# A parameter row copied to 128 partitions: the row's tile at full height, its load on another queue

## The edit

The tile par_row gets 128 partitions in place of one. GpSimd fills its first 700 columns with zeros and VectorE the other 912; ScalarE's queue waits for both and then loads the parameter row into partition 0, where before the row was loaded from SyncE's queue as its second transfer. The row of ones is gone: the stationary operand of step B is column 0 of the identity (a one on partition 0, zeros below) repeated 128 times, so each product has 128 rows on both sides, of which only the first adds to the sum.

```diff
-        par_row = sb("par_row", [1, NPAR])
-        one_row = sb("one_row", [1, P])
+        par_row = sb("par_row", [P, NPAR])
...
         def _(sp):
             sp.dma_start(xs[:, 1, 0], x_d[1, 0:P]).then_inc(l_x[1], 16)
-            sp.dma_start(par_row[:], par_d.unsqueeze(0)).then_inc(l_par, 16)
             sp.dma_start(wqkv[:], wqkv_d).then_inc(l_wqkv, 16)
...
+            pool.memset(par_row[:, 0:700], 0.0).then_inc(par_zeroed, 1)
             pool.memset(halfc[:, 0:8], -0.5)
...
             act.dma_start(consts[:], consts_d).then_inc(l_consts, 16)
             act.dma_start(xs[:, 0], x_d[0].rearrange("(t p) d -> p t d", p=P)).then_inc(l_x[0], 16)
+            act.wait_ge(par_zeroed, 2)
+            act.dma_start(par_row[0:1], par_d.unsqueeze(0)).then_inc(l_par, 16)
...
-            dve.memset(one_row[:], 1.0)
             dve.memset(warm[:], 0.0).then_inc(warm_ready, 1)
+            dve.memset(par_row[:, 700:], 0.0).then_inc(par_zeroed, 1)
...
-                    pe.matmul(out[:, 0:w], one_row[:], par_row[:, at:at + w], start=True, stop=True).then_inc(par_psum, 1)
+                    pe.matmul(out[:, 0:w], ident[:, 0:1].broadcast_to([P, P]), par_row[:, at:at + w], start=True, stop=True).then_inc(par_psum, 1)
```

More of the change, by code:

```diff
@@ L273, in build @@
         l_consts, l_x1_late, l_par, l_mask = (sem(n) for n in ("l_consts", "l_x1_late", "l_par", "l_mask"))
-        par_psum, par_ready = sem("par_psum"), sem("par_ready")
+        par_psum, par_ready, par_zeroed = sem("par_psum"), sem("par_ready"), sem("par_zeroed")
         l_wqkv, l_wo, l_init = (sem(n) for n in ("l_wqkv", "l_wo", "l_init"))
```

## What the kernel has to compute

```python
# x: (4, 256, 256) float32
x = x + 0.5 * ffn(layernorm(x))       # the first 256 tokens only: 16 experts, each 256 -> 176 -> 256,
                                      # all experts evaluated, weighted by the routing
x = x + attn(layernorm(x))            # qkv = x @ Wqkv.T; windowed attention, 16 heads of 16, beside a
                                      # fast-weight branch with 4 heads of 64; both added, then @ Wo.T
x = x + 0.5 * ffn(layernorm(x))
# Per-column parameters used inside attn:
aq, ak = rmsnorm(q, q_norm_w), rmsnorm(k, k_norm_w)
fq = silu(q) * qk_scale[:, 0] + qk_offset[:, 0]
fk = silu(k) * qk_scale[:, 1] + qk_offset[:, 1]
lr = softplus(x @ lr_w.T + lr_b + BASE_LR_INV)
ttt = rmsnorm(ttt, ttt_norm_w)
```

## The kernel as it stood

| what | before |
|---|---|
| median of three runs | 273.29 us (273.3, 273.29, 269.33) |
| the profiled execution's own time | 269.17 us |
| its span, from the first to the last recorded instruction | 267.4 us |
| TensorE busy | 260.6 us (97%) |
| VectorE / ScalarE / GpSimd busy | 201.4 / 135.0 / 144.3 us |
| mean granted TensorE clock | 0.994 |
| TensorE's share of the chain that ended last | 72% |
| DMA, 12.88 MB in all | nearly all of it in the first 32 us |

### Profiler output for the unedited kernel

The page is one execution under the profiler, slowest core; times in us unless marked ns, Lnnn a source line. Parts: engine busy times, 40 slices in busy tenths (PEclk is TensorE's granted clock), DMA queues, the critical chain, the costliest instruction groups (busy, mean ns, idle before and its releaser), DMA issues.

```text
span 267.4 us, 6810 instructions
## 1 busy us (share of the span) xinstructions
PE 260.6 (97%) x2498; PEld 216.4 (81%) x2498; DVE 201.4 (75%) x607; ACT 135.0 (50%) x411; POOL 144.3 (54%) x206
## 2 busy tenths in 40 slices
PE   8999899999999999999999999999999999999996
PEld 6599699896898888986678788887778787888985
DVE  3652759675999768767678899979897697899782
ACT  1472355657544485564856675254637557242310
POOL 8159636941794234971497166714981395431421
PEclk9799999999999999999999999999999999999999
DMA  7999600000000000000000000000000000000001
GB/s 269 417 422 356 246 4 0 4 0 2 0 4 22 0 4 0 23 0 2 0 2 1 4 0 22 1 2 0 2 4 1 2 0 22 0 4 2 0 22 59
DMA packets 5666, 12.88 MB, mean 48 GB/s; under 512 B 1665, under 2 KB 3841, under 8 KB 5634
## 3 DMA queue, kind: packets, MB, share of 16 engines
q1 hardware_dynamic: 5218, 12.08, 11.9%
q10 hardware_dynamic: 416, 0.37, 0.4%
HBM read 11.40 MB, written 1.05 MB: 47 GB/s over the span
## 4 chain that ended last, share of the span: by engine, by line
PE 72%; DVE 8%; ACT 4%; issue 4%; POOL 3%; DVEq 0%; ACTq 0%; POOLq 0%
PE GU L863 21%; PE DN L874 12%; PE XY L898 5%; PE PT L959 5%; PE PT L971 4%; PE SC L948 4%; PE SC L941 3%; PE XY L1044 3%; PE XY L900 2%; PE TR L995 2%; PE XY L1026 2%; PE XY L1050 1%; PE XY L1012 1%; PE TR L907 1%; ACT pS L568 1%
## 5 line engine op out<-in xcount | busy, mean ns | idle before, releaser
L863 PE MATMUL GU<-fxT,wff 128*128 128x128 f32 x640 | 79.1, 277 | 0.5 <-DVE fb L666 0.5
L863 PEld LDWEIGHTS GU<-fxT,wff 128*128 128x128 f32 x640 | 75.4, 192 | 4.0 <-issue 1.7
L410 POOL TENSOR_TENSOR fh<-fb,coefx 128x256 f32<-128x256 f32 x44 | 32.7, 753 | 29.6 <-DVE fb L666 19.9
L874 PE MATMUL DN<-wff,fh 128*128 128x256 f32 x176 | 44.7, 385 | 0.0
L874 PEld LDWEIGHTS DN<-wff,fh 128*128 128x128 f32 x176 | 31.0, 190 | 4.4 <-issue 1.0
L499 ACT ACTIVATE fth<-GU 128x256 f32<-128x256 f32 x40 | 15.4, 385 | 26.7 <-PE GU L863 26.6
L665 DVE SCALAR_TENSOR_TENSOR fb<-fth,GU 128x256 f32<-128x256 f32 x40 | 16.7, 417 | 13.6 <-ACT fth L499 12.7
L568 ACT ACTIVATE pS<-SC,nmax 128x128 f32<-128x128 f32 x64 | 18.3, 375 | 6.7 <-DVE nmax L740 6.7
L568 ACT ACTIVATE pS<-pS,nmax 128x128 f32<-128x128 f32 x64 | 20.3, 393 | 2.0 <-DVE nmax L730 2.0
L959 PE MATMUL PT<-consts,pS 128*128 128x128 f32 x128 | 19.7, 277 | 0.3 <-ACT oS L582 0.3
L666 DVE TENSOR_TENSOR fb<-fb,GU 128x256 f32<-128x256 f32 x40 | 16.8, 420 | 1.4
(11 more groups left out here) (161 smaller groups left out, 556.0 us busy)
## 6 DMA issues: line engine op xcount, KB each, us to landing
wff<-wff_dram SPq DMA_DIRECT2D x11, 768.0 KB, 10.3
out<-xs SPq DMA_DIRECT2D x8, 128.0 KB, 1.7
wqkv<-wqkv_dram SPq DMA_DIRECT2D x1, 780.0 KB, 4.6
xs<-x_dram SPq DMA_DIRECT2D x2, 256.0 KB, 10.7
xs<-x_dram SPq DMA_DIRECT2D x2, 128.0 KB, 4.4
xs<-x_dram ACTq DMA_DIRECT2D x1, 256.0 KB, 3.0
mask<-mask_dram SPq DMA_DIRECT2D x1, 256.0 KB, 13.3
wo<-wo_dram SPq DMA_DIRECT2D x1, 256.0 KB, 10.4
```

What stands on the lines that cost most here:

```text
L410: pool.tensor_tensor(heads(fh[:, m % 3], 2, P), heads(fb[:, m % 2], 2, P), coefx[:, t * P:(t + 1) * P].unsqueeze(1).broadcast_to([P, 2, P] ...
L863: mm = pe.matmul(gate_up(m)[:, (2 * g + a) * P:(2 * g + a + 1) * P], wff[:, 2 * i + a, (2 * g + k) * P:(2 * g + k + 1) * P], fxT[:, t, k * ...
L874: mm = pe.matmul(DN[:, 0:D], fh[:, m % 3, a * P:(a + 1) * P], wff[:, 2 * i + a, 2 * D:3 * D], start=(i == 0 and a == 0), stop=(i == NU - 1 ...
```

## Timing with the edit

The edit cost 0.82% of the run time.

| what | before | after |
|---|---|---|
| median of 20 runs | 273.30 us (269.24 to 274.01) | 273.42 us (271.40 to 273.79) |
| span of the profiled execution | 267.4 us | 271.7 us |
| the profiled execution's own time | 269.17 us | 273.46 us |
| TensorE busy | 260.6 us (97%) | 261.0 us (96%) |
| first expert unit starts | 13.04 us | 17.35 us |

The medians agree within 0.12 us, but not the runs. Those of before fall into three groups: 4 near 269.2 to 269.7 us, 3 near 270.8 to 270.9 us, 13 from 273.1 to 274.0 us. After the change the fastest of 20 takes 271.4 us. The ratio is 1.0082, interval 1.0050 to 1.0115; it leaves out runs more than 1.5% above the fastest of their kernel, which takes most of the upper group of before out, and so it says that the quick runs are gone.

What follows compares the result with a forecast made beforehand. TensorE, 97% busy, was taken as the bound: 1.7 us saved from the clock against products 0.3 us late gave 1.4 us less, 267.9 us beside the quickest run's 269.3 us. Predicted 268.0 us, range 266.8 to 272.0 us.

Steps and rivals of the forecast that it cites:

- the row lands at about 5.0 us and the products start 0.3 us late: Parameter row's load on ScalarE's queue: there at about 5.0 us, judged by an earlier load's 1.15 to 4.2 us; costs 0.3 us.
- The issue times: VectorE zeroes 912 columns in 0.95 us, ScalarE issues the row at about 2.0 us, GpSimd's first statistics move 0.6 us, within slack.
- No drop of the clock with full-height copies, worth 1.7 us: TensorE's half clock, about 7.9 to 11.3 us behind one-row products, would vanish with products 128 rows high: -1.7 us.
- That the zero-tile products ahead of the copies had kept the full clock: TensorE's 128-row zero-tile products before the one-row products were read as having kept granted clock 1.00.
- The 273 us runs of before as a longer stretch at half clock, which the change would end: Two runs at 273.3 us: if a longer half clock from the same cause, the change ends it; called the likeliest case.
- The strongest way to the other side: The 273.3 us mode has another cause and stays; row lands near 5.8 us, TensorE's gap keeps its clock low: 274.1 us.

## Review

### Why the prediction was wrong

**The main cause.** The change moved the parameter row's load out of SyncE's queue, so the projection weights behind it were issued 0.37 us sooner (1.15 us in place of 1.52 us) and their larger packets then shared the DMA engines with the loads of ScalarE's queue. The load of the first tokens (xs 0) on that queue, issued at the same time as before, was there at 8.11 us in place of 4.20 us, and the parameter row behind it at 8.4 us. TensorE idled 3.60 us, and its copies of the row then ran at half pace (3.71 us in place of 1.92 us). With the projection weights held back behind the zero fills of the row's tile, and nothing else altered, the changed kernel took 268.14 us in place of 273.42 us. The move of the load alone, without the height, took 276.61 us; the height alone, with the load in its old place, 268.48 us beside 272.97 us of before. So the change is a gain of about 1% and a loss of about 2% by the ratios (0.9897, interval 0.9852 to 0.9942, and 1.0213, interval 1.0091 to 1.0336).

**The step that failed: the row lands at about 5.0 us and the products start 0.3 us late.** The prediction took the 3.0 us of a load of the same queue in the trace before and kept it for the new order. That load had been served before the weights took the engines: in 2 to 4 us ScalarE's queue moved 0.37 MB in 416 packets, all it had. After the change it moved 0.15 MB in 182 packets beside 176 larger ones of SyncE's queue. The products started 3.69 us late (8.42 us in place of 4.73 us), not 0.3. The diff line that was read as a removal was also a move forward of all that stood behind it. This agrees with the Trainium skill, "DMA: Bandwidth & Descriptors", section "Queues, rings and completion order": each DMA engine takes turns between the queues that have work, packet by packet. From 3 to 7 us of the changed kernel the two queues moved 239 and 235 packets, and 0.24 MB against 1.36 MB. Equal turns were unequal bytes: 1.0 KB a packet against 5.8 KB.

**The issue times** were right: VectorE's fill of 912 columns took 0.82 us, which is what plain scaling of GpSimd's 1.38 us for 1,536 columns gives (the prediction put 0.95), ScalarE issued the row at 1.97 us (2.0), and GpSimd's first statistics moved from 4.64 to 5.26 us (0.6 us), which no run with an early row shows on TensorE's path.

**No drop of the clock with full-height copies, worth 1.7 us,** was right in kind where the row came in time: the first projection took 1.96 us with the height alone, 2.80 us before, and none of the 20 runs with full-height copies and early loads records a drop of note (mean granted clock 0.999 or 1.000, at most 269.13 us), where the quick runs of before read 0.994. The size was off. With the height alone the first expert unit came 0.65 us sooner than in the quick run of before (12.39 us against 13.04 us), since the copies took 2.79 us in place of 1.92 us: the clock rose only in their midst. With 22 zero products ahead it was up before the copies, and the way from the first copy to the first expert unit took 6.75 us, against 8.31 us before and 7.78 us with the height alone. That is 1.56 us less than before, near the 1.7 us.

**That the zero-tile products ahead of the copies had kept the full clock** was a misreading. The granted clock reads 1.00 there, but their durations contradict it. Products of before by tile (ns: least, median, most), the zero products and the first expert unit, same form:

```profile
L823 PE MATMUL DN<-warm x16: 274/421/579, 1.2 to 4.5; 128*128 128x128 f32 x16
...
L863 PE MATMUL GU<-fxT,wff x16: 273/275/275, 13.0 to 14.7; 128*128 128x128 f32 x16
```

421 ns against 275 ns: most of the zero products ran at 1.2 GHz, and the clock rose near their end. In the changed kernel it did not rise in them at all:

```profile
L824 PE MATMUL DN<-warm x16: 421/421/579, 1.0 to 4.4; 128*128 128x128 f32 x16
```

The Trainium skill, "TensorE: Matmul & The Clock Gate", section "Part 1: The HAM clock gate (the "warmup" mystery)", says that the throttled state is the default and that activity releases it; the trace agrees, as the products that come first are the slow ones. So the copies follow a slow start. Where full-height copies came without a gap, the clock rose in their midst; where 3.60 us of idleness lay ahead of them, they ran at half pace.

**The 273 us runs of before as a longer stretch at half clock, which the change would end,** was right as to what ends them. With full-height copies and early loads all 20 runs of two kernels took 269.13 us or less, while 13 of the 25 of before beside them took 272.97 us or more. Holding the weights back in the kernel before, with its one-row copies, left them in place (4 of 10). A run of that version at 270.67 us shows a longer half clock in its trace, until about 14.4 us in place of 11.3 us. The 273 us runs are of another kind: all 13 read a mean granted clock of 1.000, where the quick ones read 0.994 and the middle ones 0.987. So no drop is recorded in them, and a half clock could only be one that stood from the start, as in the changed kernel's profile, which reads 1.000 beside copies at half pace. None of them was profiled, and their cause stays open. The full-height copies differ from the one-row ones in their operands too (a one and zeros for a row of ones, and zeros below the row); height and content were not told apart.

**The strongest way to the other side** named the mechanism, a row late behind saturated transfers and a gap that keeps the clock low, with the row at 5.8 us; it came at 8.4 us. Its 274.1 us lies near the measured 273.42 us, but its row is 2.6 us early and it leaves the 273 us runs as they were, so the nearness is in part luck. Filling the gap won back 1.90 us: with 22 zero products in place of 8 the copies took 1.93 us in place of 3.71 us, and the kernel 271.24 us.

### What to carry to other kernels

Taking a transfer out of a queue issues all behind it sooner; look for what the next large one will then share the DMA engines with, since a latency read from the old order does not hold in the new one. Small packets that the first work waits for should be moving before a queue of large packets starts: here one wait ahead of 780 KB, which was needed only at 9.6 us, was worth 5.3 us. In this kernel the copy with a single row was worth making high, but only with its operand there in time, or with the wait filled.

### What the runs showed of the hardware

The column of the granted clock is not to be trusted at the start of a trace: in the changed kernel it reads 1.00 in every window of the first 20 us, as in this one, while the products there took nearly twice as long.

```profile
10.00:11.00 1.00, 1.00 (x3) 0.48 (x2) 0.61 (x2) 0.00 (x0) 0.00 (x0) 1.00 1.07 449
```

The copies of 512 columns had a median of 1,061 ns there, and of 592 ns in the same kernel with 22 zero products ahead in place of 8. Durations of products of one form are the check.

With a 780 KB load on one queue issued 0.37 us sooner (1.15 us in place of 1.52 us), a 256 KB load on the other queue, itself issued at the same time, arrived 3.9 us later (8.11 us in place of 4.20 us). With the 780 KB issued at 1.97 us it was there at 4.18 us.
